# Zero-padding the 64-row rest of the latent query contraction to 128 partitions

**Profiler page.** The page is one execution under the profiler, slowest core; times in us unless marked ns, Lnnn a source line. Parts: engine busy times, 40 slices in busy tenths (PEclk is TensorE's granted clock), DMA queues, the critical chain, the costliest instruction groups (busy, mean ns, idle before and its releaser), DMA issues.

```text
span 1069.5 us, 13614 instructions; the slowest of 8 cores (1043.2 to 1069.5 us)
## 1 busy us (share of the span) xinstructions
PE 1022.2 (96%) x4868; PEld 653.9 (61%) x4868; DVE 567.7 (53%) x1237; ACT 392.5 (37%) x817; POOL 183.8 (17%) x266
## 2 busy tenths in 40 slices
PE   5999999999999999999999999999999999899996
PEld 4676786787775342366656666665544546756565
DVE  6662652645344723376665565555444336647486
ACT  1432433434413522255454444444433223231241
POOL 1210210312231422230000000000012122001141
PEclk9988888999999965699999999999999999899999
DMA  8700000000031000040000000000071000000000
GB/s 268 211 2 0 1 2 0 1 1 1 1 70 50 1 1 0 0 122 2 1 1 2 1 1 1 2 1 1 1 213 45 1 1 0 1 1 1 1 1 10
DMA packets 20066, 27.17 MB, mean 25 GB/s; under 512 B 3864, under 2 KB 16416, under 8 KB 19872
## 3 DMA queue, kind: packets, MB, share of 16 engines
q1 hardware_dynamic: 20000, 26.31, 8.8%
HBM read 26.04 MB, written 0.26 MB: 25 GB/s over the span
## 4 chain that ended last, share of the span: by engine, by line
PE 82%; DVE 8%; issue 3%; PEld 2%; ACT 2%; PEldq 1%; DMA 1%; SPq 0%; POOLq 0%; POOL 0%; DVEq 0%; ACTq 0%
PE l1a_score L1426 11%; PE l0a_proj L423 6%; PE l1a_pv L1461 6%; PE l1a_turned L1439 6%; PE l0a_pv L493 5%; PE l0a_y L532 5%; PE l0a_score L475 4%; PE f2b_hid L2555 3%; PE f1b_hid L1737 3%; PE l1a_pv L1478 2%; PE l1r_rotary L1259 2%; PE l1r_rotary L1258 2%; PE l1r_latent L1258 2%; PE l1r_latent L1259 2%; PE f2b_out L2585 2%
## 5 line engine op out<-in xcount | busy, mean ns | idle before, releaser
L1532 DVE TENSOR_REDUCE l1a_neg_max<-l1a_score 128x1 f32<-128x128 f32 (+7 forms) x128 | 96.5, 757 | 53.9 <-PE l1a_score L1429 46.5
L1507 ACT ACTIVATE l1a_probs<-l1a_score,l1a_neg_max 128x128 f32<-128x128 f32 (+7 forms) x128 | 94.2, 740 | 46.1 <-issue 22.9
L1494 ACT COPY l1w_q<-l1a_turned 128x512 f32<-128x512 f32 (+3 forms) x96 | 45.8, 478 | 117.3 <-PE l1a_turned L1439 117.2
L1439 PE MATMUL l1a_turned<-g_ident,l1a_probs 128*128 128x128 f32 x576 | 81.2, 276 | 5.1 <-ACT l1a_probs L1507 2.6
L386 POOL TENSOR_SCALAR_AFFINE_SELECT l0a_probs<-l0a_probs 64x256 f32<-64x256 f32 x112 | 47.6, 425 | 199.6 <-ACT l0a_probs L599 182.4
L1439 PEld LDWEIGHTS l1a_turned<-g_ident,l1a_probs 128*128 128x128 f32 x576 | 63.6, 141 | 21.0 <-ACT l1a_probs L1507 10.2
L1426 PE MATMUL l1a_score<-l1w_kB,l1q_q 128*128 128x512 f32 (+3 forms) x192 | 74.3, 496 | 0.0
L1426 PE MATMUL l1a_score<-l1w_kA,l1q_q 128*128 128x512 f32 (+3 forms) x192 | 72.7, 488 | 0.8 <-DVEq L97 0.8
L1461 PE MATMUL l1a_pv<-l1w_q,l1w_c 128*64 128x256 f32 x576 | 69.2, 384 | 2.5 <-DVE l1w_q L1494 1.6
L493 PEld LDWEIGHTS l0a_pv<-l0a_v,l0a_probs 128*128 128x128 f32 x480 | 62.8, 208 | 11.9 <-issue 10.0
L493 PE MATMUL l0a_pv<-l0a_v,l0a_probs 128*128 128x129 f32 x480 | 66.7, 297 | 1.8 <-DVE l0a_enc L686 1.7
(11 more groups left out here) (394 smaller groups left out, 1789.8 us busy)
## 6 DMA issues: line engine op xcount, KB each, us to landing
f2w_w<-in_f_w SPq DMA_DIRECT2D x2, 1280.0 KB
l0w_o<-in_L_attn_out_kernel SPq DMA_DIRECT2D x1, 2048.0 KB, 21.7
g_slot<-in_L_attn_W_o SPq DMA_DIRECT2D x1, 2048.0 KB, 22.4
g_slot<-in_f_w SPq DMA_DIRECT2D x2, 1024.0 KB, 7.5
l0w_q<-in_L_attn_q_kernel SPq DMA_DIRECT2D x1, 1536.0 KB, 15.5
g_slot<-in_l_qcT SPq DMA_DIRECT2D x1, 1536.0 KB, 13.3
g_x<-in_L_attn_x SPq DMA_DIRECT2D x4, 256.0 KB, 5.0
g_slot<-in_L_attn_W_idx SPq DMA_DIRECT2D x1, 1024.0 KB, 6.8
```

The source lines that it names most:

```text
L1439: ins = nc.tensor.transpose(turned[bank][:, (j % CHUNK) * P:(j % CHUNK + 1) * P], probs[:, slot(i, u) + j * P:slot(i, u) + (j + 1) * P], G ...
L1494: copy(probsT[:, u % 2, c * CHUNK:c * CHUNK + tiles, u // 2], turned[bank][:, 0:tiles * P].rearrange("p (j t) -> p j t", j=tiles)).then_in ...
L1507: nc.scalar.activation(probs[:, at:at + width], score[:, at:at + width], ACT.Exp, bias=neg_max[:, u:u + 1], accum_out=row_sum[:, u:u + 1]) ...
L1532: nc.vector.tensor_reduce(neg_max[:, u:u + 1], score[:, at:at + (i + 1) * P], AX.X, ALU.max, negate=True)\
```

**Timings so far.**

| what | value |
|---|---|
| median of 3 runs | 1050.95 us (1049.4 to 1074.42) |
| profiled execution, the slowest core's span | 1069.5 us |
| spans of the eight cores in it | 1043.2 to 1069.5 us |
| mean granted TensorE clock of a core | 0.937 to 0.969 |
| TensorE busy, share of the span | 1022.2 us, 96% |
| VectorE, ScalarE, GpSimd busy | 567.7, 392.5, 183.8 us |
| line 1258 (128 rows) in the query stage, 64 instructions | 847 and 862 ns each |
| line 1259 (64 rows) in the query stage, 64 instructions | 858 and 858 ns each |
| line 1214, rotary add on GpSimd, 64x512, 31 instructions | 1259 ns each |

**Reference program.**

```python
c = x @ W_c                       # 64 per token
cp = x @ W_cp                     # QL = 192 per token
q_c = (cp @ W_qc)                 # 16 heads of 128
k_c = (c @ W_kc)
q_r = _apply_rope(cp @ W_qr)      # 16 heads of 64
k_r = _apply_rope(x @ W_kr)       # 64, shared by the heads
scores = einsum('bhqd,bhkd->bhqk', cat(q_c, q_r), cat(k_c, k_r)) / sqrt(192)   # causal, softmax
```

**Change tried.**

`q1` and `cp1` are declared on all 128 partitions. GpSimd clears partitions 64 to 127 of both (2048 and 1024 float32 numbers per partition) in the stage of layer 0's feed-forward, after its first two small memsets and before the rest of its work. The writers of `q1` and `cp1` fill partitions 0 to 63 as before. The products of line 1259 (of the kernel before) then take 128 rows, of which 64 are zeros on both sides.

```diff
                 nc.gpsimd.memset(A.future[:], 0.0).then_inc(cleared, 1)
                 pool.wait_ge(cleared, 2)
+                nc.gpsimd.memset(A.q1[QREST:P], 0.0).then_inc(cleared, 1)
+                pool.wait_ge(cleared, 3)
+                nc.gpsimd.memset(A.cp1[QREST:P, 0], 0.0).then_inc(cleared, 1)
+                pool.wait_ge(cleared, 4)
                 nc.gpsimd.affine_select(out=A.identb[:], ...
...
-                    nc.vector.tensor_copy(A.q1[:, half, P:2 * P], rest[n]).then_inc(copied, 1)
+                    nc.vector.tensor_copy(A.q1[0:QREST, half, P:2 * P], rest[n]).then_inc(copied, 1)
...
-        W.q0, W.q1 = W.q01[:, 0], W.q01[0:QREST, 1]
+        W.q0, W.q1 = W.q01[:, 0], W.q01[:, 1]
...
-        W.cp1 = W.sb("cp1", [QREST, NB, SEQ])
+        W.cp1 = W.sb("cp1", [P, NB, SEQ])
...
-                             (W.q0[:, :, 0:P], I["l1_qr"][0:P]), (W.q1[:, :, 0:P], I["l1_qr"][P:QL])):
+                             (W.q0[:, :, 0:P], I["l1_qr"][0:P]), (W.q1[0:QREST, :, 0:P], I["l1_qr"][P:QL])):
...
-                    nc.scalar.copy(W.cp1[:, 0, cols(n)], cp1[n][0:QREST])
+                    nc.scalar.copy(W.cp1[0:QREST, 0, cols(n)], cp1[n][0:QREST])
```

**Forecast.** The prediction took TensorE to bound the query stage, its clock following how much of the array works; 28 + 1.5 - 2 - 1 = 26.5 us less gave 1025 us, between 1019 and 1052.

**Effect.** New time over old: 0.966, so faster.

The kernel after takes 1015.95 us (median of 4, 1015.19 to 1016.31) against 1050.95 us before (1049.4 to 1050.96 in three executions): a ratio of 0.966, 95% interval 0.9646 to 0.9679, or 35 us less.

The account below looks back on a forecast made before the run.

Parts of the forecast that it names:

- the clock would come back a few microseconds after its fall, or not fall: Query stage: with every large product full, the half-clock stretch of 58.8 us mostly goes; 28 us less.
- The 2 us allowed for this stretch: Query stage: about 2 us taken off the gain for a short stretch at half clock before the clock recovers.
- the clock before came back within about 2 us of the start of 16 products on 128 rows: Query stage before the change: clock back long before that group's 5.05 us are over, read as following the array's working share.
- seven slots at full clock would take four pairs of 1.05 us each: Query stage's half-clock stretch: 29.4 us at full clock, 31 us with small products, in place of 58.8; 28 us less.
- nothing outside the seven slots and the group of 16 would change: Query stage: the sum counts gains only there, 28 and 1.5 us; no instructions are removed.
- for which 1.5 was forecast: Group of 16 products on all 128 rows, query stage: another 1.5 us less.
- The memsets, about 1 us: Two memsets delay GpSimd's bias adds by an estimated 3 us; with slack before TensorE needs them, about 1 us lost.
- the other engines allow the pace: Query stage, full-clock window: no engine other than TensorE is busy for more than 5.96 of 7.73 us.
- 26.5 us for the stage: Sum of the terms, 28 + 1.5 - 2 - 1 us less, on all cores alike.

**Why the prediction missed its range.**

The main cause of the 35 us is the TensorE clock in the query stage. Before, it fell to half behind a burst of short products and stayed there, with TensorE always busy, because half of the product time ran on 64 of the 128 rows; with zeros on the other 64 it comes back in about 4 us. The seven pairs of heads that ran at half clock (seven of the stage's 16 slots) went from 59.0 to 28.4 us on core 3. Two runs show that it is the rows: with all large products on 64 rows and no height changes, the clock was at half for over 100 us and the kernel took 1063.78 us; with all on 128 rows and a tiny 64-row product behind each, the clock came back in about 7 us and it took 1029.18 us. The end of the height changes is the smaller part: with the short products cut away, so that the clock stays full in both kernels, the change takes 6.9 us off the stage. By that an estimated 25 to 30 of the 37.4 us that the query stage lost are the clock's (37.4 less 6.9, or less the 12 us that 64 pairs at 0.19 us would give).

Point by point:

- That the clock would come back a few microseconds after its fall, or not fall: right. It fell at the end of the same burst of short products and was at 1.00 again about 4 us later; on one of the eight cores it did not fall. The 2 us allowed for this stretch are right too: the query stage is 73.9 us on the core without the fall and 75.6 on the others. Zeros in the added rows count as work for the clock: the run with the tiny products computes with the same numbers as the kernel before and changes height as well, and its clock recovers. The Trainium skill ("TensorE: Matmul & The Clock Gate", What's actually happening) says that the gate follows how busy TensorE has been recently. By that rule alone, read as busy time, the clock should have recovered before the change as well: it showed 52 of 52 us busy at 0.50. Here the busy column is not the activity that counts.
- That the clock before came back within about 2 us of the start of 16 products on 128 rows: read a little short. It was 2.8 us on the core that was read (442.81 to about 445.6), and up to 5.5 us on others, on every core before the group of 16 was over. The reading drawn from it, that full rows bring the clock back, holds.
- That seven slots at full clock would take four pairs of 1.05 us each, 31 us with the small products and about 33 with the 2 us lost at half clock: this step failed. They took 28.4 us, since a pair takes 0.86 us once all products have one height. The 1.05 us was read off products that alternate between 128 and 64 rows, and was taken for the price of a product; 0.19 us of it was a weight load that was not done ahead, for the change to remove. The Trainium skill ("TensorE: Matmul & The Clock Gate", Part 3, The mechanism) says that a weight load is pulled ahead of running products when its rows do not conflict with theirs or when it goes to the background buffer. After the change all loads take the same 128 rows as the running products, so only the second case fits, and their even 0.43 us agrees with it; before, at each change of height, the load started together with its product, behind 0.76 us without one.
- That nothing outside the seven slots and the group of 16 would change: wrong for the same reason. On core 3 the stage lost 37.4 us; 30.6 in the seven slots and 2.6 in the group of 16 (6.08 to 3.45 us, for which 1.5 was forecast) leave 4.1 us. Of these 3.3 came off the other nine slots, at full clock already, and 0.8 off the two bursts.
- The memsets, about 1 us: they cost 2.8 us of GpSimd time and none of the chain's; the first large product starts 0.2 us later on core 7, no more than the first product of layer 0's feed-forward already did.
- That the other engines allow the pace: true for the seven slots, where TensorE stayed busy, not at the end of the stage, where VectorE and GpSimd set it. In a run of the kernel after with the bursts cut away that loop takes 4.06 us a slot against 3.4 us of products. This caps what the height changes give: 6.9 us, where the clock is full in both kernels, out of the 12 us that 64 pairs at 0.19 us would be.

In sum the prediction had 26.5 us for the stage, and it gave 37.4: on core 3 4.6 more in the seven slots, 1.1 in the group of 16, 4.1 in the rest, and 1 for the memsets. The kernel gained 35 us, 2.4 less than the stage. On core 3 the attention behind it takes 324.1 us in place of 322.9 and starts with a short fall of the clock (0.50 from 404 to 406 us), which the kernel before does not have there; on core 7 the whole 38 us arrive. How the small rest splits was not followed.

**What to carry to other kernels.**

Look for a stretch where TensorE is busy all the time at a granted clock of 0.50, and look at the rows of its products: a contraction of 192 cut in 128 and 64 cost no less here than 128 and 128 (693 and 697 ns for one instruction of 64 and of 128 rows), and padding the 64 with zeros gave the clock back. Read the start-to-start time of products where their height stays the same, and compare it with where it changes, before a duration is taken as fixed. When TensorE gets faster, add up the loop of the other engines per slot: it takes part of the gain.

**What the runs showed that was not expected.**

- A change of height between products of 64 and 128 rows costs 0.19 us at full clock (pairs of instructions 1.054 and 0.86 us apart) and 0.3 us at half clock (2.00 and 1.71 us). A tiny 64x8 product behind each large one made that 0.3 us at full clock.
- Alternating products of 128 and 64 rows neither bring the clock down nor up again: it stayed at 1.00 for the 68 us looked at where no burst came, and at 0.50 for over 50 us after one. Products all of 64 rows brought it down in the first slots, on all eight cores. TensorE had there waited 0.9 us before the first product and up to 1.6 us for the first rotation; the same two waits in the kernel after, where all products have 128 rows, left the clock at 1.00.
